# The convolution's taps in one load and gathered by TensorE, the output scales' turn through DRAM ahead of them, and new orders of all engines

**Profiler page.** The page is one execution under the profiler, slowest core; times in us unless marked ns, Lnnn a source line. Parts: engine busy times, 40 slices in busy tenths (PEclk is TensorE's granted clock), DMA queues, the critical chain, the costliest instruction groups (busy, mean ns, idle before and its releaser), DMA issues. The chain is left out here.

```text
span 133.3 us, 2536 instructions
## 1 busy us (share of the span) xinstructions
PE 111.7 (84%) x850; PEld 86.5 (65%) x850; DVE 93.8 (70%) x251; ACT 63.4 (48%) x139; POOL 46.7 (35%) x56
## 2 busy tenths in 40 slices
PE   1759999999999999100599999999999999899970
PEld 1538599999898899000579886786868554554620
DVE  0086998979999970004996799897775687678762
ACT  4638799876758654000515754536464030503320
POOL 1117000056290768000366969876483000000000
PEclk9999999999999999955559999999999999999997
DMA  3899999600000010021029004969499699993223
GB/s 107 258 333 420 401 416 413 193 4 2 6 1 2 2 7 0 0 47 31 2 95 212 13 0 140 249 143 184 162 187 269 176 212 252 195 234 140 81 108 128
DMA packets 20623, 19.40 MB, mean 146 GB/s; under 512 B 3392, under 2 KB 16256, under 8 KB 20224
## 3 DMA queue, kind: packets, MB, share of 16 engines
q1 hardware_dynamic: 19456, 17.13, 48.4%
q10 hardware_dynamic: 1152, 2.10, 4.8%
HBM read 15.02 MB, written 4.20 MB: 144 GB/s over the span
## 5 line engine op out<-in xcount | busy, mean ns | idle before, releaser
L385 POOL TENSOR_TENSOR probs<-probs,row_inv 128x512 f32<-128x512 f32 x16 | 16.7, 1049 | 16.1 <-DVE row_inv L907 16.1
L1291 PE MATMUL bank<-keys_diag,queries 64*128 64x128 f32 x128 | 10.2, 303 | 11.2 <-DVE probs L897 11.2
L1265 PE MATMUL bank<-mixed_hi,qkv_sign 128*128 128x256 f32 x72 | 17.7, 288 | 0.0
L525 ACT ACTIVATE probs<-probs 128x512 f32<-128x512 f32 x16 | 10.0, 627 | 15.2 <-DVE probs L897 15.2
L1266 PE MATMUL bank<-mixed_lo,qkv_sign 128*128 128x256 f32 x72 | 16.9, 278 | 0.0
L1291 PEld LDWEIGHTS bank<-keys_diag,queries 64*128 64x128 f32 x128 | 8.6, 204 | 12.5 <-issue 12.4
L531 ACT ACTIVATE probsT<-bank 128x512 f32<-128x512 f32 x16 | 9.6, 598 | 11.6 <-PE bank L1303 11.5
L391 POOL TENSOR_TENSOR x_all<-x_all,o_out 128x512 f32<-128x512 f32 x7 | 8.9, 1273 | 15.8 <-DVE o_out L921 15.8
L1327 PE MATMUL bank<-wo_sign,attn_hi 128*128 128x512 f32 x32 | 14.2, 443 | 0.0
L1265 PEld LDWEIGHTS bank<-mixed_hi,qkv_sign 128*128 128x128 f32 x72 | 13.5, 188 | 0.5 <-ACT queries L515 0.2
L367 POOL TENSOR_TENSOR keys_diag<-kv,keymask 128x512 f32<-128x512 f32 x8 | 8.3, 1041 | 15.6 <-DVE calm L876 15.6
(11 more groups left out here) (132 smaller groups left out, 223.8 us busy)
## 6 DMA issues: line engine op xcount, KB each, us to landing
rows_sb<-x_turned SPq DMA_DIRECT2D x24, 256.0 KB, 4.6
x_all<-in_x_rows SPq DMA_DIRECT2D x4, 512.0 KB, 8.9
x_turned<-x_all ACTq DMA_DIRECT2D x8, 256.0 KB, 3.4
out_rows<-x_all SPq DMA_DIRECT2D x8, 256.0 KB, 2.1
qkvT_sb<-in_qkvT SPq DMA_DIRECT2D x4, 384.0 KB, 6.0
rows_sb<-in_qkv_rows SPq DMA_DIRECT2D x1, 1536.0 KB, 10.3
rows_sb<-in_wo_rows SPq DMA_DIRECT2D x1, 1024.0 KB, 13.2
woT_sb<-in_woT SPq DMA_DIRECT2D x1, 1024.0 KB, 15.2
```

What stands on the lines that cost most here:

```text
L385: pool.tensor_tensor(probs[:, t % 2, h, :, :], probs[:, t % 2, h, :, :], row_inv[:, t % 2, h, :].unsqueeze(2).to_broadcast([P, HALF, TOKENS]),
L525: nc.scalar.activation(probs[:, t % 2, h, :, :], probs[:, t % 2, h, :, :], ACT.Exp, scale=float(DIM) ** -0.5).then_inc(exp_ready, 1)
L1265: mm(dst, w, mixed_hi[:, ph, cols(i % 2, PAIR)], start=(ph == 0 and n % 2 == 0), stop=False)
L1291: last = mm(ps_scores[h][:, s * P:(s + 1) * P], queries[rows, PER_TILE * t + s, :, :], keys_diag[rows, t % 2, s, :, :].rearrange("p g k -> ...
```

**Old kernel.**

| | us |
|---|---|
| median of 3 runs | 134.75 |
| lowest, highest | 133.85, 135.06 |
| the profiled execution, its own time | 135.08 |
| its span, first to last instruction | 133.3 |
| busy: TensorE, VectorE, ScalarE, POOL | 111.7, 93.8, 63.4, 46.7 |

**Computes.**

```python
x = x + attention(cond_mix(x, cond))          # attention with 1-bit weights
x = x + ffn(conv(x, cond))                     # grouped convolution, then experts
# cond_mix: per sample, a 32x32 mix of tokens, a softmax-weighted sum of 8 given mixes
# attention: 32 heads of 16, 8 key/value heads; each linear layer is
def bitnet_linear(x, weight, scale_param):
    s = max(mean(abs(weight), axis=1), 1e-8)
    y = einsum('bsi,oi->bso', x, sign(weight / s)) * (s * scale_param)
    return nan_to_num(y, nan=0, posinf=1e6, neginf=-1e6)
# conv: width 9 along the 512 columns, 4 groups of 8 channels in, 8 out, plus a bias per sample
# ffn: router of 8 experts, the two best kept, rank-16 matrices A and Bm, times 0.5
```

**Patch.** The taps come in one load into a new tile `conv_in`, in front of the output layer's weights. POOL makes a permuted identity (`conv_rows`), and TensorE gathers the taps from `conv_in` with 12 products of 128 x 32 by 128 x 32 (`gather_conv()`, called ahead of `score(4)`) into bank 0; VectorE copies the result to `conv_w_sb` (`keep_conv_weights()`, called behind `scale_y(1)`). `convolve(0)` waits for that copy. On SyncE the scales' store follows the loads at once. And the lists of POOL, ScalarE, VectorE and TensorE are reordered; the largest moves are shown.

```diff
@@ SyncE
             sp.dma_start(rows_sb[:, BLOCKS:, :], wo_rows).then_inc(in_wo_rows, 16)
+            sp.dma_start(conv_in[:, :, :], conv_w).then_inc(in_conv, 16)
             sp.dma_start(woT_sb[:, :, :], woT).then_inc(in_woT, 16)
...
-            def load_taps():
-                for shift in range(3):
-                    for ph in range(PHASES):
-                        for g in range(CONV_GROUPS):
...
-            def spread_o_scale():
+            def store_o_scale():
                 sp.wait_ge(scale_ready, 2)
                 sp.dma_start(o_scale_dram.rearrange("(a c) -> c a", c=P), scale_all[:, BLOCKS:],
                              allow_slow_non_contiguous=True).then_inc(o_scale_stored, 16)
+
+            def spread_o_scale():
                 sp.wait_ge(o_scale_stored, 16)
...
-            load_taps()
+            store_o_scale()
             spread_o_scale()
@@ POOL
+            pool.tensor_copy(conv_rows[:, :].rearrange("p (g c q) -> p g c q", g=CONV_GROUPS, q=PHASES),
+                             ident.rearrange("p (q g c) -> p g c q", q=PHASES, g=CONV_GROUPS)
+                             ).then_inc(conv_rows_ready, 1)
...
             normalise(2, 0)
+            spread_values(2)
             spread_keys(4)
-            spread_values(2)
+            normalise(2, 1)
+            residual(0)
             spread_values(3)
-            residual(0)
-            normalise(2, 1)
+            normalise(3, 0)
             spread_keys(5)
@@ ScalarE
             exponents(3, 1)
-            scale_qkv(3, 1)
-            scale_qkv(3, 2)
             store_x1(0)
-            scale_qkv(3, 3)
             copy_probsT(2, 1)
@@ VectorE
+            def keep_conv_weights():
+                dve.wait_ge(conv_w_done, 1)
+                v.tensor_copy(conv_w_sb[:, :, :].rearrange("p g o -> p (g o)"),
+                              ps_conv_w[0:WINDOW, 0:P]).then_inc(conv_w_ready, 1)
...
             low_part(2, 0)
-            o_scales()
             row_tops(0, 0)
...
-            low_part(3, 0)
             full_mixed(3, 1)
             row_totals(1, 0)
+            o_scales()
+            turn_values(1)
             row_tops(2, 0)
+            row_inverses(1, 0)
             row_totals(1, 1)
             attn_low(0)
-            row_inverses(1, 0)
+            shift_rows(2, 0)
+            row_tops(2, 1)
             row_inverses(1, 1)
-            row_tops(2, 1)
-            shift_rows(2, 0)
             shift_rows(2, 1)
+            low_part(3, 0)
             low_part(3, 1)
             row_totals(2, 0)
+            row_tops(3, 0)
+            row_tops(3, 1)
+            row_totals(2, 1)
+            row_inverses(2, 0)
+            safe_o = bound_o()
             guard_qkv(2, safe_qkv)
-            turn_values(1)
-            row_tops(3, 0)
-            row_inverses(2, 0)
-            row_tops(3, 1)
-            safe_o = bound_o()
             shift_rows(3, 0)
             shift_rows(3, 1)
             scale_y(0, safe_o)
             attn_low(1)
-            row_totals(2, 1)
             row_inverses(2, 1)
...
             scale_y(1, safe_o)
+            keep_conv_weights()
+            attn_low(2)
@@ TensorE
+            def gather_conv():
+                pe.wait_ge(in_conv, 16)
+                pe.wait_ge(conv_rows_ready, 1)
+                pe.wait_ge(mixed_full, 2 * PAIRS)
+                taps = conv_in[:, :, :].rearrange("p sh (q g o) -> p sh g q o", q=PHASES, g=CONV_GROUPS)
+                for shift in range(3):
+                    for g in range(CONV_GROUPS):
+                        last = mm(ps_conv_w[TOKENS * shift:TOKENS * (shift + 1), TOKENS * g:TOKENS * (g + 1)],
+                                  conv_rows[:, TOKENS * g:TOKENS * (g + 1)], taps[:, shift, g, :, :], start=True, stop=True)
+                last.then_inc(conv_w_done, 1)
...
             turn_probs(1, 1)
             project(3, 0)
+            project(3, 1)
+            turn_probs(2, 0)
             attend(1)
-            turn_probs(2, 0)
-            project(3, 1)
+            gather_conv()
             score(4)
             project_out(1)
...
             attend(3)
+            convolve(0)
             score(6)
-            convolve(0)
```

More of the change, by code:

```diff
@@ L80, in build @@
         conv_ctx_b = sb("conv_ctx_b", [1, P])
+        conv_rows = sb("conv_rows", [P, P])
         value_rows = sb("value_rows", [P, P])
@@ L589, in _ @@
             scale_qkv(0, 4)
+            sign_wo(0)
             scale_qkv(0, 5)
@@ L638, in _ @@
             exponents(4, 1)
+            scale_qkv(3, 5)
             copy_probsT(3, 1)
             exponents(5, 0)
+            store_x1(1)
+            copy_probsT(4, 0)
+            attn_high(3)
             exponents(5, 1)
-            attn_high(3)
-            copy_probsT(4, 0)
-            store_x1(1)
             copy_probsT(4, 1)
+            store_x1(2)
             exponents(6, 0)
-            store_x1(2)
             attn_high(4)
@@ L650, in _ @@
             exponents(6, 1)
+            store_x1(3)
             copy_probsT(5, 1)
             copy_convT(0)
-            store_x1(3)
             attn_high(5)
             copy_probsT(6, 0)
+            copy_probsT(6, 1)
             exponents(7, 0)
+            exponents(7, 1)
             store_x1(4)
-            copy_probsT(6, 1)
-            exponents(7, 1)
             copy_convT(1)
+            gate_exponent(0)
             attn_high(6)
             copy_probsT(7, 0)
-            gate_exponent(0)
             copy_probsT(7, 1)
@@ L668, in _ @@
             copy_convT(2)
-            store_x1(6)
             gate_exponent(1)
             copy_gatedT(1)
+            store_x1(6)
             copy_convT(3)
@@ L1083, in _ @@
+            attn_low(2)
             row_inverses(4, 0)
-            attn_low(2)
             row_tops(5, 0)
-            guard_qkv(3, safe_qkv)
-            row_totals(4, 1)
             row_tops(5, 1)
             shift_rows(5, 0)
+            guard_qkv(3, safe_qkv)
             shift_rows(5, 1)
+            row_totals(4, 1)
+            scale_y(2, safe_o)
             row_inverses(4, 1)
             row_totals(5, 0)
-            scale_y(2, safe_o)
+            attn_low(3)
+            row_inverses(5, 0)
@@ L1094, in _ @@
             row_totals(5, 1)
-            attn_low(3)
             row_tops(6, 0)
-            row_inverses(5, 0)
+            row_tops(6, 1)
             shift_rows(6, 0)
-            row_tops(6, 1)
+            row_inverses(5, 1)
             shift_rows(6, 1)
-            row_inverses(5, 1)
             scale_y(3, safe_o)
+            row_totals(6, 0)
+            attn_low(4)
             turn_values(3)
-            attn_low(4)
-            row_totals(6, 0)
+            bias_conv(0)
             row_inverses(6, 0)
+            row_totals(6, 1)
@@ L1107, in _ @@
+            row_inverses(6, 1)
             row_tops(7, 0)
-            bias_conv(0)
             shift_rows(7, 0)
-            row_totals(6, 1)
+            scale_y(4, safe_o)
             row_tops(7, 1)
-            row_inverses(6, 1)
-            scale_y(4, safe_o)
             attn_low(5)
+            bias_conv(1)
+            shift_rows(7, 1)
             row_totals(7, 0)
+            row_totals(7, 1)
             row_inverses(7, 0)
-            shift_rows(7, 1)
-            bias_conv(1)
+            gate_top(0)
@@ L1141, in _ @@
             gate_apply(2)
+            finish(1)
             bias_conv(4)
-            finish(1)
             bias_conv(5)
@@ L1392, in _ @@
             mix(2, 0)
-            turn_scale_v()
             project_first(mixed_lo, 1, (0, 1))
             project_first(mixed_lo, 1, (2, 3))
+            project_first(mixed_lo, 1, (4, 5))
             mix(2, 1)
-            project_first(mixed_lo, 1, (4, 5))
+            turn_scale_v()
             total_bound()
+            mix(3, 0)
             project(1, 0)
             project(1, 1)
-            mix(3, 0)
             score(0)
```

129 lines of the change are left out of this document (62 added, 67 removed).

**Effect.** The edit saved 4.4% of the run time.

| | us | ratio to before, 95% interval |
|---|---|---|
| forecast | 126.2 (123.0 to 130.4) | |
| changed kernel, median of 4 | 129.58 (127.82 to 130.42) | 0.9561 [0.9438, 0.9684] |
| before, beside it | 134.44 | |
| profiled execution of the changed kernel | 130.42, span 128.6 | |

A forecast was written before the change was run, and what follows sets the result against it. Bound: scales queued behind 48 tap loads, leaving a TensorE hole, then half-speed clock. Span 133.3 - 7.1 (wait) - 2.5 (clock) + 0.3 (copy) + 0.4 (orders) = 124.4, plus 1.8 gives 126.2 us; range 123.0 to 130.4.

The forecast's parts named there:

- the second rival: TensorE's hole before score(4): the clock falls all the same, the 2.5 us stay lost, 128.7 us; chance 0.32.
- The hole and its cause: VectorE's 11.8 us wait in bound_o() and TensorE's 11.0 before score come from scales queued behind 48 tap loads on SyncE.
- o_scales() moved down, the turn, the wait: Scales written at 40.8, 13.15 us through DRAM, VectorE waits 4.0 us in bound_o() instead of 11.8; 7.1 us gained.
- land like a row store: First rival, scales' store on SyncE: it lands in 2.1 us, turn takes 7.05, total 124.0 us; chance 0.13.
- spread_keys(4) and the gather: Before score(4): guard_qkv(2), needed by POOL's spread_keys(4), ends 0.1 us before shift_rows(3, 1); the gather fills TensorE's hole; both cost nothing.
- my low end: Lower estimate for the twelve gathering products on TensorE, 0.9 us, half of the 1.7 reckoned from score's passes.
- The start, taken as 0 with 0.7 both ways: Start phase: own_weights(0, 1), turn_scale_v and mix(3, 0) move by one or two instructions; cost 0, within 0.7 us.
- The clock holds and the 2.5 us come back: TensorE idle only 2.2 us before score(4), so score(4) and project_out(1) regain full speed, 2.5 us gained.
- New orders, taken as 0.4: residual(0) on POOL behind normalise(2, 1) delays store_x1(0) and ScalarE's copy_probsT(2, 1); counted as 0.4 us lost.
- cancel: VectorE before bound_o(): low_part(3, 0) and o_scales() removed earlier come back, net zero; row_totals(2, 1) adds 0.67, arrival about 50.0.
- The sum: Whole kernel: span 133.3 - 7.1 - 2.5 + 0.3 + 0.4 = 124.4, plus 1.8 around it, 126.2 us.

The follow-up runs named there:

- taps alone: Kernel before with only the one tap load, gather, copy and scales' store behind the loads; all other orders old, o_scales() early: 124.31 us, ratio 0.9108.
- orders alone: Changed kernel's new instruction lists on all engines, but with the 48 tap loads and the scales' store behind them as before, no gather: 137.73 us, ratio 1.0148.
- the early start: Changed kernel unaltered, run and profiled once more; its first bound was totalled at 24.49 us instead of 27.34. Profiled execution 128.41 us, median 129.87, ratio 0.9504.
- the experiment on its pieces: Changed kernel with the scales stored as 128 pieces of 16 bytes instead of 512 of 4 bytes (scales in wrong order): 126.0 us, ratio 0.928.
- VectorE's list alone: Kernel before plus the taps' part, with VectorE's order from the changed kernel but o_scales() early, other engines' lists old: 128.44 us, ratio 0.9472.
- the filled hole: Changed kernel with twelve unused identity products on TensorE between gather_conv() and score(4): 129.49 us, ratio 0.9591.
- the scales early: Changed kernel with only o_scales() put back in front of row_tops(0, 0): 126.69 us; once more, 124.38 us, ratio 0.9191.
- taps alone, again: Second round of the kernel before with only the taps' part and all other orders old: 121.9 us, ratio 0.9006.

**Why the prediction was right, and which terms were off.**

The chain of the forecast (taps, store, turn, wait, score(4)) came as described. Its main figure, 126.2 within 1.5, did not: the median of 129.58 lies in the range because the range took in the second rival, and that rival's mechanism came. The terms one by one:

**The hole and its cause: right.** The scales behind 48 issues were the wait; taps alone removes it, orders alone keeps it (10.51 us).

**o_scales() moved down, the turn, the wait: right.** Forecast: store at 40.8, turn 13.15, wait 4.0, score(4) at 57.6. With the early start: 40.27, 13.62, 4.00 and 57.84. With the late one: 43.11, 13.05, 3.36 and 60.11. That 57.84 meets 57.6 so closely is partly luck: counted from the total, score(4) comes 33.4 us later and not 32.3, and the total is 0.8 us earlier than the 25.28 that the forecast starts from. That the store would not land like a row store is shown by the experiment on its pieces.

**spread_keys(4) and the gather: right.** POOL's spread did not hold score(4), whose release is shift_rows; the gather took 0.75 us in the hole, a little under my low end of 0.9.

**The start, taken as 0 with 0.7 both ways: the largest miss of the profiled run, 2.06 us.** It is not the moves at the start: taps alone, with the old order, was late once (27.68) and early once (25.24), and the new order is, start for start, 0.3 to 0.9 us earlier (24.45 to 24.95 against 25.24 and 25.28 with an early start, 26.77 to 27.35 against 27.68 with a late one, where nothing is added at the start). What I had not seen is that the old wait covered such a shift. Why the products run at half their later rate up to 13 to 15 us in some executions and up to 19 or 20 in others stays open. By the Trainium skill, TensorE: Matmul & The Clock Gate, section "What's actually happening", the number of slow first products differs from run to run of one kernel. The two lengths look like that, but the granted clock in these rows reads 1.00, so that the grant is the cause no row here shows.

**"The clock holds and the 2.5 us come back": wrong, the second rival (0.32) named what came.** I had estimated 2.2 us without work; they were 3.77 (and 4.41). For the 3.77 the gather was 0.95 us briefer than reckoned, score(4) came 0.45 later after the total and the products ahead of the gather ended 0.2 earlier after it. The length of a hole is not all that counts, either: with VectorE's list alone the grant fell after waits of 0.58 and 1.20 us, while the 1.20 us left in the filled hole kept it at 1.00. The fall cost 1.7 us by the rows of score(4) and project_out(1), and 0.9 at the end by the filled hole, not 2.5. With the early start the profiled execution took 128.41, beside that rival's 128.7, but by terms that cancel: 0.8 less for the start, 1.1 more from total to score(4), 0.5 less behind it.

**New orders, taken as 0.4: too little.** With the clock at 1.00 the stretch from score(4) to the end is 66.0 us with the old lists and 66.9 to 67.6 with the new, so 0.9 to 1.6. Ahead of score(4) they lose too, 1.7 us with the scales early (30.7 against 29.0 from the total): I reckoned against the kernel before, where the moved calls "cancel", and never against the taps' part alone. One loss is in the rows: low_part(3, 0) and (3, 1), now back to back, take 2.64 us for the pair, where taps alone took 1.02 and 0.92. How the rest divides over the engines stays open.

**The sum.** From the stretches, profiled execution against forecast: 2.06 (start) + 0.45 (60.11 - 27.34 against 57.6 - 25.28) + 1.7 (68.5 against 66.8) = 4.2, which is 130.42 - 126.2. By the filled hole the last 1.7 are 0.9 for the clock and 0.8 for the orders behind score(4).

**What to carry to other kernels.**

A long wait is also a cover: before pricing its removal, list what varies or runs late ahead of it, because that is exposed afterwards. When a change has two halves, forecast each half alone against the kernel before; here the half that removed the queue was worth 9 to 10%, and the reordering around it took half of that back, most of it by moving the one instruction whose result has to travel 13 us. A value that must go through DRAM should be produced as early as its inputs allow, and stored in pieces larger than single floats.

**What the hardware showed that I had not expected.**

**Two instructions that slow each other.** The pair of low_part takes 2.64 us in the changed kernel; meanwhile POOL runs spread_values:

```profile
48.21 1.49 POOL L376 TENSOR_TENSOR vals_diag<-values_t,valmask 128x512 f32<-128x512 f32 x1
```

It takes 1.04 us at 53.88, where VectorE waits; the median low_part takes 0.68. So when they meet, the one that comes second is longer. In taps alone, again, that was spread_values, with 1.49 us too, while low_part(3, 1) ahead of it had itself met the end of a normalise:

```profile
45.70 0.92 DVE L763 TENSOR_TENSOR mixed_lo<-mixed,mixed_hi 128x512 fp32r<-128x512 f32 x1
```

```profile
46.03 1.49 POOL L376 TENSOR_TENSOR vals_diag<-values_t,valmask 128x512 f32<-128x512 f32 x1
```

The Trainium skill, SBUF — State Buffer, section "Who interferes with whom", says that a VectorE instruction with two SBUF inputs contends with a GpSimd instruction that reads SBUF, one blocking the other. low_part has two such inputs, and the rows agree. The smallest sums of bound_o() show it too: in taps alone, again, the 1 x 1 addition of L847 took 0.97 us beside spread_values, and 0.15 in the changed kernel where POOL was idle.

**Small pieces.** 512 pieces of 4 bytes landed in 8.2 to 8.9 us in every kernel here, 128 pieces of 16 bytes in 1.4 (one kernel).

**A start in two lengths**, with the same granted clock of 1.00 and about the same transfer rate (some 400 GB/s) in both.
